# Second attention of a vision tower: heads in pairs on 32-row strips of TensorE, two PSUM banks for one instruction

**Profiler page.** How to read it: one execution, slowest core, us unless ns; L and a number is a source line. 1 busy time by engine, 2 the same in 40 slices (tenths; PEclk the granted TensorE clock), 3 DMA queues, 4 the chain that set the end, 5 groups by cost and what they waited for, 6 DMA issues and landing times.

```text
span 6135.6 us, 101495 instructions
## 1 busy us (share of the span) xinstructions
PE 5165.2 (84%) x35108; PEld 3767.9 (61%) x35108; DVE 3323.9 (54%) x11156; ACT 1643.1 (27%) x3617; POOL 769.8 (13%) x1764
## 2 busy tenths in 40 slices
PE   4788888888888888888888888888888888888567
PEld 3566666666666666666666666666666666665255
DVE  4555555566555555664555556655555555554443
ACT  2232233222322332223223322232233222321100
POOL 1201111111011111110111111101111111000000
PEclk8888899988888999888889898888898988888677
DMA  1000000000000000000000000000000000000000
GB/s 52 4 3 5 3 5 4 5 5 5 3 5 3 5 4 5 5 5 3 5 3 5 4 5 5 5 3 5 3 5 4 5 5 3 3 1 4 24 0 0
DMA packets 19027, 34.42 MB, mean 6 GB/s; under 512 B 3102, under 2 KB 12560, under 8 KB 17856
## 3 DMA queue, kind: packets, MB, share of 16 engines
q1 hardware_dynamic: 10048, 18.85, 1.0%
q10 hardware_dynamic: 8448, 8.42, 0.5%
HBM read 18.78 MB, written 8.50 MB: 4 GB/s over the span
## 4 chain that ended last, share of the span: by engine, by line
PE 61%; DVE 25%; issue 9%; ACT 4%; DMA 0%; DVEq 0%; SPq 0%; POOL 0%; ACTq 0%; POOLq 0%
PE PS L678 60%; DVE t_mtok L1601 3%; DVE t_qkb L1586 2%; DVE t_qk L1471 2%; DVE PS L1480 2%; ACT t_h L1162 1%; DVE t_smalla L1403 1%; DVE t_mtok L1480 1%; DVE t_sq L1572 1%; DVE t_qr L1574 1%; DVE t_rsum L1641 1%; ACT t_qkb L1185 1%; DVE t_y L1499 1%; ACT t_qkb L1189 1%; DVE t_smalla L1404 1%
## 5 line engine op out<-in xcount | busy, mean ns | idle before, releaser
L678 PE MATMUL PS<-t_qk 128*86 128x214 f32 (+2 forms) x3072 | 709.7, 343 | 132.4 <-issue 128.3
L678 PE MATMUL PS<-t_shift,t_identb 128*128 128x256 bf16 (+4 forms) x2592 | 696.1, 270 | 0.0
L678 PE MATMUL PS<-t_qr,t_km 128*128 128x256 f32 x2048 | 647.2, 412 | 17.3 <-ACT t_pqlast L1250 17.3
L678 PEld LDWEIGHTS PS<-t_qk 128*86 128x86 f32 x3072 | 454.8, 183 | 247.0 <-issue 177.8
L1494 DVE SCALAR_TENSOR_TENSOR t_att<-t_relm,PS 86x470 f32<-86x470 f32 x512 | 327.1, 639 | 388.5 <-PE PS L678 349.5
L1202 ACT ACTIVATE t_att<-t_att 86x470 f32<-86x470 f32 x512 | 303.7, 593 | 865.5 <-DVE t_att L1494 828.9
L678 PE MATMUL PS<-t_qkb 128*128 128x256 bf16 (+3 forms) x2560 | 413.6, 289 | 129.9 <-ACT t_qkb L1189 66.9
L1480 DVE CUSTOM_DVE_ANT_0 PS<-PS,t_biasq 86x86 f32<-86x86 f32 (+2 forms) x1536 | 436.0, 352 | 86.7 <-PE PS L678 86.4
L678 PEld LDWEIGHTS PS<-t_qkb 128*86 128x86 bf16 (+2 forms) x2560 | 228.2, 133 | 336.7 <-issue 106.9
L678 PEld LDWEIGHTS PS<-t_qr,t_km 128*128 128x128 f32 x2048 | 349.2, 203 | 118.3 <-issue 25.9
L1628 DVE TENSOR_SCALAR t_km<-t_qr,t_headmask 128x256 f32<-128x256 f32 x512 | 193.8, 409 | 386.2 <-PE PS L678 385.3
(11 more groups left out here) (305 smaller groups left out, 9216.6 us busy)
## 6 DMA issues: line engine op xcount, KB each, us to landing
t_img<-in_x SPq DMA_DIRECT2D x32, 256.0 KB, 2.6
out_tokens<-t_osb ACTq DMA_DIRECT2D x32, 172.0 KB
out_tokens<-t_osb ACTq DMA_DIRECT2D x32, 85.0 KB
t_wq<-in_wq SPq DMA_DIRECT2D x1, 1024.0 KB
t_wo<-in_wo SPq DMA_DIRECT2D x1, 1024.0 KB
t_wq<-in_ew SPq DMA_DIRECT2D x1, 1024.0 KB, 6.9
t_wo<-in_ew SPq DMA_DIRECT2D x1, 1024.0 KB, 9.0
t_biasq<-in_ew SPq DMA_DIRECT2D x1, 1024.0 KB, 12.2
```

Source lines behind the costliest of these rows:

```text
L678: return pe.matmul(o, l, r, start=start, stop=stop, skip_group_check=loose)
```

**Old kernel.**

| | us |
|---|---|
| median of three executions | 6142.29 |
| lowest, highest | 6141.77, 6145.09 |
| span of the profiled execution | 6135.6 |
| TensorE (PE) busy in it | 5165.2 (84%) |
| VectorE (DVE) busy | 3323.9 (54%) |
| ScalarE (ACT) busy | 1643.1 (27%) |
| mean granted TensorE clock | 0.879 of full speed |

**Task.**

```python
        q, k, v = qkv[:, :, 0], qkv[:, :, 1], qkv[:, :, 2]      # (B, S, 16, 16)
        q = layer_norm(q, q_gamma, q_beta)
        k = layer_norm(k, k_gamma, k_beta)
        q, k = apply_rope(q, k)
        q = q.astype(jnp.float32) * D ** (-0.5)
        attn = jnp.einsum('bqhd,bkhd->bhqk', q, k)
        attn = jax.nn.softmax(attn, axis=-1)
        out = jnp.einsum('bhqk,bkhd->bqhd', attn, v).reshape(B, S, C)
        out = jnp.einsum('bsc,oc->bso', out, w_proj) + b_proj
```

**Patch.**

- Heads are handled in eight pairs (h, h+2). The two heads of a pair lie in neighbouring strips of 32 rows. A matmul contracts over the 32 rows of its strip, and the two heads of a pair write into two PSUM banks.
- A strip holds two heads, an even and an odd one. The keys are masked by parity: two masked copies of all keys in an image (`km`, and two of `kmb`) where there were 16 of each, one per head. `km` is now written in `middle`, behind the first two maxima.
- DVE takes the maxima, and ACT the exponentials, of two heads in one instruction over both banks. So the scores of a pair wait for the exponential of the pair before, where a head waited for the one two heads back; the same holds for the rough pass.
- The shift is added by a matmul over the same strips; its rows, the maxima of the 257th token and three small tables follow the new order of the heads. `shift1` has all 128 rows in use, spread over four strips.
- The numbers of matmuls in the rough pass, in the scores and in the context stay as they were.

```diff
@@ -54,6 +54,18 @@
...
 MASKED = -1e30
+
+
+PAIRS = [(4 * g + p, 4 * g + p + 2) for g in range(4) for p in range(2)]
+
+
+def place(h):
+
+    return h // 8, (h % 8) // 2, h % 2
+
+
+
+BY_ROW = [8 * c + 2 * r + p for r in range(4) for c in range(2) for p in range(2)]
 SLOPES = [float(np.float32(np.float32(2.0 ** (-8.0 / H)) ** np.float32(n + 1))) for n in range(H)]
...
@@ -298,16 +314,16 @@
...
         qr = sb("qr", [P, 4, T])
-        km = sb("km", [P, 4, 256])
+        km = sb("km", [P, 2, C, 256])
         q1b = qkb[:, 0:2, :]
-        kmb = qkb[:, 4:8, 0:256]
+        kmb = qkb[:, 4:8, 0:256].rearrange("p (e c) n -> p e c n", e=2)
         v1x = sb("v1x", [P, 2, H, 32])
         vlast = sb("vlast", [H, H, 32])
-        qlast = sb("qlast", [P, C, H])
+        qlast = sb("qlast", [P, C, 4, 32])
         klast = sb("klast", [P, C, H])
-        mlast = sb("mlast", [H, 1])
+        mlast = sb("mlast", [P, 1])
         mcol1 = sb("mcol1", [P, 2, H])
-        mtok1 = sb("mtok1", [P, 2, H])
+        mtok1 = sb("mtok1", [P, 2, 4, 32])
         shift1 = sb("shift1", [P, T], BF16)
...
@@ -930,32 +947,33 @@
...
                 pe.wait_ge(q1b_ready.sem, q1b_ready.at(i, 1))
-                for h in range(H):
-                    if h >= 2:
-                        pe.wait_ge(rowmax1.sem, rowmax1.at(i, h - 1))
-                    else:
-                        pe.wait_ge(last_max.sem, last_max.at(i, h + 1))
-                    pe.wait_ge(kmb_ready.sem, kmb_ready.at(i, h + 1))
+                pe.wait_ge(last_max.sem, last_max.at(i, 2))
+                for n, pair in enumerate(PAIRS):
+                    pe.wait_ge(kmb_ready.sem, kmb_ready.at(i, n % 2 + 1))
+                    if n:
+                        pe.wait_ge(rowmax1.sem, rowmax1.at(i, n))
                     for t in range(2):
-                        m = mm(PS[:, 4 + h % 2, 256 * t:256 * t + 256], q1b[:, h // 8, t * P:(t + 1) * P],
-                               kmb[:, h % 4, :])
+                        for x, h in enumerate(pair):
+                            c, r, e = place(h)
+                            strip = slice(32 * r, 32 * r + 32)
+                            m = mm(PS[:, 4 + x, 256 * t:256 * t + 256], q1b[strip, c, t * P:(t + 1) * P],
+                                   kmb[strip, e, c, :])
                     m.then_inc(rough1.sem, 1)
-                    if h % 2:
-                        yield
+                    yield
                 pe.wait_ge(max1_ready.sem, max1_ready.at(i, 1))
                 for t in range(2):
-                    m = mm(PS[0:H, 4, t * P:(t + 1) * P], mtok1[:, t, :], ident[:, :])
+                    m = mm(PS[:, 4, t * P:(t + 1) * P], mtok1[:, t, :, :].rearrange("p r n -> p (r n)"), ident[:, :])
                 m.then_inc(max1_turned.sem, 1)
...
                     mm(PS[0:H, 5, 0:T], klast[:, c, :], qr[:, c, :], c == 0, False)
-                mm(PS[0:H, 5, 0:T], identb[:, :], shift1[:, :], False, True)
+                mm(PS[0:H, 5, 0:T], rowselb[:, :], shift1[:, :], False, True)
                 pe.wait_ge(slast_ready.sem, slast_ready.at(i, 1))
...
                     for c in range(C):
-                        mm(PS[:, 4, H * t:H * t + H], qr[:, 2 + c, t * P:(t + 1) * P], qlast[:, c, :],
+                        mm(PS[:, 4, H * t:H * t + H], qr[:, 2 + c, t * P:(t + 1) * P], qlast[:, c, :, 0:4],
                            c == 0, False)
...
@@ -965,7 +983,7 @@
...
                 def context(g):
-                    pe.wait_ge(probs1.sem, probs1.at(i, 4 * g + 4))
+                    pe.wait_ge(probs1.sem, probs1.at(i, 2 * g + 2))
                     if g >= 2:
...
@@ -976,24 +994,33 @@
...
                             k = 32 * (h % 4)
-                            mm(PS[k:k + 32, 2 + g % 2, 256:257], v1x[:, t, h, :], pqlast[:, t, h:h + 1], False,
+                            j = BY_ROW.index(h)
+                            mm(PS[k:k + 32, 2 + g % 2, 256:257], v1x[:, t, h, :], pqlast[:, t, j:j + 1], False,
                                False, loose=True)
...
-                for h in range(H):
-                    c = h // 8
-                    if h >= 2:
-                        pe.wait_ge(probs1.sem, probs1.at(i, h - 1))
-                    pe.wait_ge(km_ready.sem, km_ready.at(i, h + 1))
+                for n, pair in enumerate(PAIRS):
+                    if n:
+                        pe.wait_ge(probs1.sem, probs1.at(i, n))
+                    pe.wait_ge(km_ready.sem, km_ready.at(i, n % 2 + 1))
                     for t in range(2):
-                        o = PS[:, h % 2, 256 * t:256 * t + 256]
-                        mm(o, km[:, h % 4, t * P:(t + 1) * P], qr[:, c, 0:256], True, False)
-                        m = mm(o, identb[:, h:h + 1].broadcast_to([P, P]), shift1[:, 0:256], False, True)
+                        cols = slice(256 * t, 256 * t + 256)
+                        for x, h in enumerate(pair):
+                            c, r, e = place(h)
+                            strip = slice(32 * r, 32 * r + 32)
+                            mm(PS[:, x, cols], km[strip, e, c, t * P:(t + 1) * P], qr[strip, c, 0:256], True, False)
+                        for x, h in enumerate(pair):
+                            c, r, e = place(h)
+                            strip, j = slice(32 * r, 32 * r + 32), BY_ROW.index(h)
+                            m = mm(PS[:, x, cols], rowselb[strip, j:j + 1].broadcast_to([32, P]),
+                                   shift1[strip, 0:256], False, True)
                     m.then_inc(scores1.sem, 1)
                     yield
-                    if h % 4 == 1 and h > 4:
-                        context(h // 4 - 1)
+                    yield
+                    if n % 2 == 0 and n:
+                        context(n // 2 - 1)
+                    yield
                     yield
...
@@ -1257,15 +1284,17 @@
...
-                for h in range(H):
-                    if h % 4 == 2 and h > 4:
-                        keep(h // 4 - 1)
-                    yield
-                    act.wait_ge(scores1.sem, scores1.at(i, h + 1))
-                    if h >= 8:
-                        act.wait_ge(pv1.sem, pv1.at(i, h // 4 - 1))
-                    A(pr1[:, h % 8, :, :], PS[:, h % 2, :].rearrange("p (t n) -> p t n", t=2), ACT.Exp)\
+                for n, (h, _) in enumerate(PAIRS):
+                    if n % 2 and n > 1:
+                        keep(n // 2 - 1)
+                    yield
+                    act.wait_ge(scores1.sem, scores1.at(i, n + 1))
+                    if n >= 4:
+                        act.wait_ge(pv1.sem, pv1.at(i, n // 2 - 1))
+                    A(pr1[:, h % 8:h % 8 + 3:2, :, :], PS[:, 0:2, :].rearrange("p x (t n) -> p x t n", t=2), ACT.Exp)\
                         .then_inc(probs1.sem, 1)
+                    yield
+                    yield
                     yield
...
@@ -1553,7 +1584,7 @@
...
                 V.tensor_tensor(vlast[:, :, 0:16], PS[0:H, 4, 0:256].rearrange("p (h d) -> p h d", h=H),
-                                ident[0:H, 0:H].unsqueeze(2).broadcast_to([H, H, 16]), op=ALU.mult)\
+                                byrow[:, :].unsqueeze(2).broadcast_to([H, H, 16]), op=ALU.mult)\
                     .then_inc(vlast_ready.sem, 1)
...
@@ -1577,38 +1608,38 @@
...
                 dve.wait_ge(rope_done.sem, rope_done.at(i, 4))
-                ch.mark(V.tensor_tensor(qlast[:, :, :], headmask[:, :, :],
-                                        qr[:, 0:2, 256:257].broadcast_to([P, C, H]), op=ALU.mult))
+                ch.mark(V.tensor_tensor(qlast[:, :, :, 0:4], headmask[:, :, :].rearrange("p c (r n) -> p c r n", r=4),
+                                        qr[:, 0:2, 256:257].unsqueeze(3).broadcast_to([P, C, 4, 4]), op=ALU.mult))
                 V.tensor_tensor(klast[:, :, :], headmask[:, :, :], qr[:, 2:4, 256:257].broadcast_to([P, C, H]),
...
                 yield
-                def rough_keys(h):
-                    V.tensor_scalar(kmb[:, h % 4, :], qr[:, 2 + h // 8, 0:256], headmask[:, h // 8, h:h + 1], None,
-                                    ALU.mult).then_inc(kmb_ready.sem, 1)
-
-                rough_keys(0)
-                rough_keys(1)
+                for e in range(2):
+                    V.tensor_scalar(kmb[:, e, :, :], qr[:, 2:4, 0:256], parity[:, e:e + 1], None, ALU.mult)\
+                        .then_inc(kmb_ready.sem, 1)
                 dve.wait_ge(rough_last.sem, rough_last.at(i, 1))
-                V.tensor_reduce(mlast[:, :], PS[0:H, 4, 0:T], axis=AX_X, op=ALU.max).then_inc(last_max.sem, 1)
+                V.tensor_reduce(mlast[:, :], PS[:, 4, 0:T], axis=AX_X, op=ALU.max).then_inc(last_max.sem, 1)
                 dve.wait_ge(rough_last.sem, rough_last.at(i, 2))
...
                 yield
-                for h in range(H):
-                    if h + 2 < H:
-                        rough_keys(h + 2)
-                    dve.wait_ge(rough1.sem, rough1.at(i, h + 1))
```

(73 more changed lines are left out.)

**After the run.** The edit cost 4.9% of the run time.

The changed kernel takes 6444.24 us (6441.42 to 6457.01) against 6143.69 us before (the median of four executions taken alongside): 1.049 times as long, with a 95% interval of 1.0477 to 1.051. The forecast was 5985 us.

What follows compares the result with a forecast made beforehand. The bound differs by stretch, PE alone in the middle of the second attention. PE's 5.2 us plus 0.5 gives 5.7 us x 31 images, 177 us, less 20 for the clock: about 5985 us, range 5880 to 6120.

Steps and rivals of the forecast that it cites:

- PE has no pause in the middle of the second attention, so time saved there counts in full: Middle of second attention: PE busy without a gap, removed PE time counts fully; 7.4 us per image, about 5.2 after waits.
- Two heads on two strips stream together; a pair takes about 0.62 us in place of 1.08: Score groups: two heads on different row strips stream together, leaving 16 groups at about 0.62 us; 7.4 us PE per image.
- 20 us given back to a lower clock: Whole kernel: of the 177 us gained over 31 images, 20 us given back to a lower clock in longer gaps.
- DVE's saving and the single buffering come to 0.5 us per image: Scores and maxima: fewer DVE masks and reductions, less waits of single-buffered pairs; 0.5 us gained per image.
- The strongest way to a slower kernel: strips do not stream together: Scores: strips don't stream together, PE saves nothing, single-buffered pairs add 1 to 2 us per image; 6190 us; slower 0.09.

**Why the prediction was wrong.**

The prediction said 5985 us, a gain; the kernel took 6444 us, a loss of 4.9%. **The main cause is TensorE's granted clock**, whose mean fell from 0.879 to 0.785. With matmuls of constants put into the changed kernel's waits and into the rough pass of the first attention, 30 per image and all useless, it took 6135 us, as much as the kernel before (ratio 0.9995), at a clock of 0.881. So the lost clock accounts for the whole loss. Two steps of the prediction failed: it counted TensorE time saved in the middle of the second attention in full, and it put the cost of a lower clock at 20 us.

Two parts of the change go with the lower clock.

- **The matmuls on 32 rows had a lower clock than the same matmuls on 128.** In the old kernel with nothing changed but the rows that a score matmul reads, the kernel took 7136 us, and in 12 of 23 images a stretch of 65 us had PE busy all the time at a clock of 0.50. PE's idle time in the attention and the rough pass after it was 8.8 us per image and 13.9 before, so its pauses aren't the reason. In the changed kernel with one head after the other, 32 rows gave 6806 us and 128 rows 6343. Not separated: strip matmuls also took longer (0.84 us for a group in place of 0.54 in the first of these runs; in the second pair of runs a pair's two token tiles took 2.36 us on one strip and 2.17 on all rows), and whatever takes that time may have a share in the lower clock. Nor does every strip matmul go with a low clock: the changed kernel's bf16 scores on strips, some 3 of the 17 us of PE work in the rough pass of the second attention, left it at 1.00. The changed kernel with its pairs kept and 128 rows in place of the strips took 6343 us, 101 less than with them: that is what the strips cost there, net of the overlap that they bring.
- **The pair form has PE work in other places.** The second head of each pair runs earlier. No head runs any more in the wait for ACT's copies at the start (2.60 us where it was 1.52), nor in the rough pass of the first attention, which has DVE busy for 17.4 us and short PE matmuls between. That stretch went from 28.2 us at 0.80 to 33.0 at 0.59. With full rows and pairs it still took 32.6, so the strips aren't its cause; with 13 useless matmuls in it, 28.1 at 0.94. With full rows the pair form cost 3.4%, some 208 us, against the kernel before, so of the 300 us about two thirds go with it. That the missing heads are the reason is argued and not shown: with the pairs two steps later, on strips, one pair ran in that stretch again, which still took 34.8 us at 0.57, and the kernel 6446 us.

Point by point:

- *PE has no pause in the middle of the second attention, so time saved there counts in full.* This step failed. The ten microseconds that the prediction read had PE busy throughout. But the stretch around them, from the first projection woven with the second attention to the rough pass of the first, took 35.1 us before and 34.5 after, while the score matmuls in it kept PE busy for 13.6 us before and 7.4 after. With the scores cut to 96 of 256 columns, and neither strips nor pairs, it was 9.2 us of scores and again 35.1 us, and that kernel took 6177 us, 0.7% more than before. The last 7.4 us of the stretch are set by DVE, which scales the queries and keys of the first attention, and by ACT, which copies them, in all three kernels: PE work taken from there makes PE's pause at the end longer (1.85 us before, 4.08 after, 2.73 with cut scores). Ahead of them PE was busy, but at a lower clock.
- *Two heads on two strips stream together; a pair takes about 0.62 us in place of 1.08.* Right. It takes 0.64 at full clock, and PE's busy time in the f32 score matmuls fell from 647 to 418 us even with more of it at half clock. The Trainium skill says as much ("TensorE: Matmul & The Clock Gate", Part 3, and its last table): matmuls on distinct row groups run concurrently.
- *20 us given back to a lower clock.* This step failed, and it is the one that turned a gain into a loss: the useless matmuls brought back 309 us, net of their own time. The prediction's own rows had the clock at 1.00 where PE was busy for 10.00 us of 10, and at 0.66 where it was busy for 7.60; it gave the second no price beyond the 20 us. That 32-row matmuls would have a lower clock stood in no row.
- *DVE's saving and the single buffering come to 0.5 us per image.* The rough pass of the second attention gained 1.3 us (21.0 to 19.7), more than that. The double exponential takes 1.02 us and the double maximum 1.22, and little waits for them: PE waits 11 us for the exponentials in the whole span and 18 us for the maxima.
- *The strongest way to a slower kernel: strips do not stream together.* The wrong rival. They do, and that doesn't help.

The same page of the Trainium skill, in "HAM oscillation — how this bites in real kernels", tells of a matmul kernel that falls back to the low clock in waits, again and again. The pauses here agree in kind: in the changed kernel the granted clock went from its upper level of 2.4 GHz to 1.2 in the 2.60 us wait at the start of an attention, and stayed there for 17 us.

**What to carry to other kernels.**

Before you shorten TensorE's work in a woven schedule, ask what fills its waits afterwards and read the granted clock stretch by stretch: a stretch with PE busy for most of its time can stay as long when PE's work in it shrinks. Packing small matmuls on row strips pays only where the clock stays up; compare the clock of the same stretch with 32 and with 128 rows before you count on the concurrency. Matmuls of constants in the waits are a cheap test that tells lost clock from lost work. They take time of their own: 17 per image in the old kernel made one stretch 1.7 us shorter and the one ahead of it 1.7 us longer.

**What was not expected of the hardware.**

- TensorE had a clock of 0.50 for 65 us in which it was busy throughout, in 12 of 23 images, when 32-row f32 matmuls took turns with 128-row bf16 ones and others (mean clock of the stretch 0.63). The same order with 128-row score matmuls ran at 0.95.
- A 32-row f32 matmul followed by a 128-row bf16 one into the same bank took 0.84 us a turn, the two on 128 rows 0.54, and the two strips of a pair with 32-row bf16 matmuls 0.64 for both heads.
- 30 useless matmuls per image, each some 0.45 us (nine in 4.07 us) at full clock, made a kernel 309 us faster.
